# Field interactions on one core: tile 0's large fields by halves of its samples, lookups moved into its ticks

## The chip, the cores and the metric

The kernel runs on one core of one Trainium2 chip. Its metric is device time in microseconds (us), the median of several executions. The core has a matrix engine (TensorE, PE in the profile, with its weight loads as PEld), VectorE (DVE), ScalarE (ACT), GpSimd (POOL) and SyncE (SP), which issues transfers. Each engine works through its own list in order and waits on semaphores. Sixteen DMA engines serve the queues of SP, ScalarE and GpSimd. SBUF is the working memory of 128 partitions, PSUM the matrix engine's output memory.

## The reference

For each of 512 samples and 39 fields an id picks a row of 16 numbers from that field's table: e is 512 x 39 x 16. Two interaction layers follow, for each sample and each of the 16 dimensions d:

```python
z = jnp.einsum('bmd,bnd->bdmn', X0, Xi).reshape(B, D, M0 * mi)
Xi = jnp.einsum('bdp,po->bod', z, W)          # twice: W0 (39*39 x 128), W1 (39*128 x 128)
```

Both layers' outputs are summed over d and concatenated (256 numbers), 16 dense numbers are added, and a tower 272 -> 512 -> 256 -> 1 with relu gives y, 512 x 1. Six tables have 1,250 rows, thirteen 1,000, and the other twenty 12,500 or 125,000.

## The kernel before

**Tiles.** The samples are worked in four tiles of 128. Fields are reordered: first the 19 small tables, then the 20 large ones. The large ones come in by an indirect transfer on GpSimd's queue each, a *gather* (L586): 128 sample rows of 16 numbers into `emb`. There are two `emb` buffers, and tile 3 gathers also 15 of its small fields, so the gathers are 20 + 20 + 20 + 35 = 95, in order of tiles, with no other work on GpSimd.

**Lookups.** The 19 small fields of tiles 0 to 2, and 4 of tile 3, are looked up with the matrix engine, in 19 groups of one to four tables. A group is *lanes* (TensorE spreads the ids over 128 partitions, ScalarE turns them into one-hot columns in two instructions, L908 and L912), *pick* (TensorE multiplies the table with them, L1205), *mask* and *add* (VectorE zeroes the blocks that are not meant, L623, and sums, L636). Groups 0 to 5 are tile 0's, 6 to 11 tile 1's, 12 to 17 tile 2's, 18 is tile 3's.

**A tile's preparation.** *wrap* copies `emb` three times side by side into `tripled` (VectorE L674 and ScalarE L806, each its share of d), once for the small and once for the large fields. *left* transposes it (TensorE L999), *keep* copies it out as the left operand (ScalarE L815 to L818, VectorE L717 to L720), 117 rows: three times 39 fields. The right operands of a pass are the same rows rotated; SP sends them inside SBUF (L539), three transfers of 39 rows a pass (two in one of the passes), into a ring of six buffers, each as its buffer is free. In tile 0 the first two passes get their right operand from TensorE instead (*twist*, L1011), and ScalarE issues one pass's.

**Ticks.** Each tile has two halves of 64 samples and each half seven passes: 14 *ticks* a tile, 56 in all. In a tick VectorE multiplies left by right (L700 in tile 0, L694 later), and TensorE contracts the products of two ticks before with W0 (L1030). In tile 0 this is done in one float32 product; in tiles 1 to 3 ScalarE rounds the product (L825) and VectorE takes the remainder (L708), and TensorE has three cheaper products. The function `schedule` (L171) writes all engines' lists from one list of steps: into each tick it puts *fillers*, with a budget of cost: the second layer's turns (L1040, L1111) and grams (L1132), its sum over fields (L1149), and the tower (L1159 to L1178). `PREPARE_AT` (L77) says in which tick of a tile the next one's wrap begins: tick 8 of tile 0 for tile 1, 6 and 9 for tiles 2 and 3.

**The beginning.** `early_steps` (L116) puts 14 of the 19 lookup groups and nearly all lanes ahead of the first tick; `pick_steps` (L136) places the other five groups one in two ticks. TensorE makes idle transposes in its waits there (`turn_idly`, L980). The first tick waits for tile 0's whole left operand, and so for its 20 gathers. SP's list begins with the ids, the constants, the small tables, the first-layer weights (`pair_w`, folded by VectorE at L642), W1 (2.5 MB) and the tower's weights; then come the right operands.

## Time and profile before

| what | us |
| --- | --- |
| median of 3 runs | 238.47 (238.24 to 239.7) |
| the profiled execution | 237.21 |
| its span | 235.4 |
| PE busy | 215.6 (92%) |
| DVE busy | 167.4 (71%) |
| ACT busy | 121.2 (52%) |
| POOL busy | 122.1 (52%) |

The span is what the profile's times count in; the execution's own time is 1.81 us more. Busy times are unions of an engine's instructions; an engine can be idle because it waits for another one, and whether that costs anything is read from the timelines and the chain of waits, which follows back from the last instruction what released what. Two views are used most: busy time by stretches of the span, and timelines of one engine.

### The profile page before, as it was taken

Reading aid. Unit: us, or ns where it says so; the run is one execution under the profiler, and the core shown is the slowest. Engines: PE = TensorE matmul, PEld = TensorE weight load, DVE = VectorE, ACT = ScalarE, POOL = GpSimd, SP = SyncE. Lnnn points to the kernel's source line nnn. Section 1 sums busy time; section 2 is a strip of 40 time slices with the busy share of each in tenths; the row PEclk is TensorE's granted clock in tenths of the full one; section 3 lists DMA queues with packets and bytes.
Section 4 is the critical chain, followed back from the end, with each engine's and each line's share of the span. In section 5 each row is a group of like instructions: output and inputs, shape, how many; then the busy total and the mean of one; then the engine's idle time right before and its main releaser. Section 6 shows DMA issues by size and latency. Waiting matters only on the chain.

```text
span 235.4 us, 4656 instructions
## 1 busy us (share of the span) xinstructions
PE 215.6 (92%) x1723; PEld 168.7 (72%) x1723; DVE 167.4 (71%) x200; ACT 121.2 (52%) x218; POOL 122.1 (52%) x99
## 2 busy tenths in 40 slices
PE   1979989989969899999999999987799999989996
PEld 1867865444635479898867889876477989767895
DVE  3499876689789988769789846568888948573101
ACT  3667655302323975176757714667658306844202
POOL 4777777777778988788878888710000000000000
PEclk9999999999999999999999999999979999999999
DMA  4999716777566566656666661002656663000000
GB/s 89 298 263 279 224 6 173 194 179 194 162 167 178 168 169 193 181 169 187 174 190 171 175 177 42 7 3 74 186 162 189 192 180 113 1 0 0 3 3 0
DMA packets 16186, 32.46 MB, mean 138 GB/s; under 512 B 5015, under 2 KB 7740, under 8 KB 16164
## 3 DMA queue, kind: packets, MB, share of 16 engines
q1 hardware_dynamic: 12968, 30.90, 45.5%
q0 software_dynamic: 3040, 0.78, 3.4%
q10 hardware_dynamic: 156, 0.48, 0.8%
q8 instruction: 14, 0.23, 0.4%
q14 instruction: 8, 0.07, 0.1%
HBM read 7.39 MB, written 0.00 MB: 31 GB/s over the span
## 4 chain that ended last, share of the span: by engine, by line
PE 61%; DVE 9%; DMA 8%; POOL 8%; issue 6%; SPq 4%; ACT 3%; DVEq 0%; ACTq 0%
PE sums L1030 26%; PE top_bank L1149 15%; POOL emb L586 8%; PE wides L1132 7%; DMA right<-left 6%; SPq L539 4%; PE turn_bank L1040 3%; DVE prod_lo L708 2%; DVE prod L700 2%; PE turn_bank L1111 2%; PE top_bank L1162 1%; PE top_bank L1170 1%; PE top_bank L1159 1%; DVE prod L694 1%; DMA emb<-tbl,ids_sb 1%
## 5 line engine op out<-in xcount | busy, mean ns | idle before, releaser
L586 POOL DMA_INDIRECT emb<-tbl,ids_sb x95 | 121.9, 1283 | 31.3 <-issue 28.7
L708 DVE TENSOR_TENSOR prod_lo<-prod,prod_hi 117x1024 fp32r<-117x1024 f32 (+1 forms) x42 | 51.1, 1219 | 7.6 <-ACT prod_hi L825 6.8
L694 DVE TENSOR_TENSOR prod<-left,right 117x1024 f32<-117x1024 f32 (+1 forms) x42 | 51.2, 1220 | 4.7 <-DMA right<-left 4.6
L825 ACT CAST prod_hi<-prod 117x1024 fp32r<-117x1024 f32 (+1 forms) x42 | 44.3, 1062 | 15.7 <-PE sums L1030 8.5
L1030 PE MATMUL sums<-prod_hi,pair_hi 117*128 117x512 f32 (+1 forms) x84 | 37.4, 445 | 4.1 <-DVE prod_lo L708 2.3
L1149 PEld LDWEIGHTS top_bank<-gram,w_sb 128*128 128x128 f32 x312 | 36.2, 192 | 2.3 <-issue 1.7
L1149 PE MATMUL top_bank<-gram,w_sb 128*128 128x128 f32 x312 | 37.5, 277 | 0.2 <-DVE gram L749 0.2
L1030 PE MATMUL sums<-prod_lo,pair_hi 117*128 117x512 f32 (+1 forms) x84 | 33.7, 401 | 0.0
L1030 PE MATMUL sums<-prod_hi,pair_lo 117*128 117x512 f32 (+1 forms) x84 | 33.6, 400 | 0.0
L864 ACT COPY gram<-wides 128x320 f32<-128x320 f32 x60 | 21.3, 438 | 13.5 <-PE wides L1132 13.5
L1030 PE MATMUL sums<-prod,x 117*128 117x512 f32 (+1 forms) x56 | 26.6, 602 | 1.3 <-DVE prod L700 0.8
L835 ACT COPY x<-sums 128x512 f32<-128x512 f32 x16 | 9.3, 587 | 30.4 <-PE sums L1030 30.3
L1030 PEld LDWEIGHTS sums<-prod_hi,pair_hi 117*128 117x128 f32 (+1 forms) x84 | 16.1, 192 | 9.7 <-issue 5.8
L1132 PEld LDWEIGHTS wides<-blocks,turned 32*128 32x128 f32 x512 | 15.8, 186 | 10.0 <-issue 7.8
L1132 PE MATMUL wides<-blocks,turned 32*128 32x80 f32 x512 | 18.1, 278 | 3.4 <-DVE left L720 1.9
L700 DVE TENSOR_TENSOR prod<-left,right 117x512 f32<-117x512 f32 (+1 forms) x24 | 15.6, 688 | 6.6 <-DMA right<-left 5.5
L1030 PEld LDWEIGHTS sums<-prod_lo,pair_hi 117*128 117x128 f32 (+1 forms) x84 | 16.1, 191 | 3.8
L1030 PEld LDWEIGHTS sums<-prod_hi,pair_lo 117*128 117x128 f32 (+1 forms) x84 | 16.2, 192 | 1.9
L636 DVE TENSOR_REDUCE emb<-gram 128x64 f32<-128x512 f32 (+2 forms) x19 | 17.0, 899 | 0.3
L1030 PEld LDWEIGHTS sums<-prod,x 117*128 117x128 f32 (+1 forms) x56 | 9.7, 189 | 10.2 <-issue 10.0
L731 DVE TENSOR_TENSOR blocks<-turn_bank,same_sb 128x624 f32<-128x624 f32 x8 | 6.4, 804 | 10.6 <-PE turn_bank L1111 10.6
L843 ACT COPY turned<-turn_bank 128x512 f32<-128x512 f32 x14 | 8.5, 605 | 5.4 <-PE turn_bank L1040 5.4
(120 smaller groups left out, 237.8 us busy)
## 6 DMA issues: line engine op xcount, KB each, us to landing
right<-left SPq DMA_DIRECT2D x152, 156.0 KB
emb<-tbl,ids_sb POOLq DMA_INDIRECT x95
gram<-small SPq DMA_DIRECT2D x3, 256.0 KB, 5.6
wt<-W_top SPq DMA_DIRECT2D x1, 768.0 KB
wt<-W_top SPq DMA_DIRECT2D x1, 512.0 KB
gram<-small SPq DMA_DIRECT2D x2, 240.0 KB, 3.4
right<-left ACTq DMA_DIRECT2D x3, 156.0 KB
x<-W_pairs SPq DMA_DIRECT2D x1, 409.5 KB
```

The lines of the kernel that those rows point to most:

```text
L539: engine.dma_start(right[r % RING][j * FIELDS:(j + 1) * FIELDS, :], left[t % 2][first:first + FIELDS, half(s)]).then_inc(right_in[r % RING ...
L586: nc.gpsimd.indirect_dma_start(emb[t % 2][:, f, :], None, tables[f], bass.IndirectOffsetOnAxis(ap=ids_sb[:, t, f:f + 1], axis=0)).then_inc ...
L636: nc.vector.tensor_reduce(emb[t % 2][:, f:f + n, :], by_block(picked_flat[i % PICKED], i).rearrange("b f h d -> b f d h"), mybir.AxisListT ...
L694: nc.vector.tensor_tensor(to[rows, :], left[t % 2][rows, half(h)], factor[rows, :], ALU.mult).then_inc(products_ready, 1)
L700: nc.vector.tensor_tensor(to[rows, cols], left[t % 2][rows, quad_columns(HALVES * h + part)], factor[rows, cols], ALU.mult).then_inc(produ ...
L708: nc.vector.tensor_tensor(prod_lo[n % LOS][rows, :], prod[n % PRODS][rows, :], prod_hi[n % HIS][rows, :].bitcast(F32), ALU.subtract).then_ ...
L825: copy(prod_hi[n % HIS][rows, :], prod[n % PRODS][rows, :]).then_inc(hi_ready, 1)
L835: copy(x1[:, quad_columns(q)], sums[:, part * BANK:(part + 1) * BANK]).then_inc(x1_out, 1)
L864: last = copy(*gram_out(s, g, h))
L1030: last = mm(sums[:, cols], weights[rows, k, :], moving, start=(i == 0 and at == 0), stop=(i == PASSES - 1 and at == len(terms) - 1))
L1132: last = mm(wides[g][:, first:first + cols], turned[n % 2][rows, c, :], blocks[rows, n % 2, c, :, :].rearrange("p b m -> p (b m)"), start= ...
L1149: last = mm(top_bank[:, 0:TILE], w1_sb[:, m, :], gram[t % 2][:, m, :], start=(m == 0), stop=(m == FIELDS - 1))
```

## The change

**Gathers.** Tile 0's 20 large fields become 10 pairs. The host lays the tables of field j and field j + 10 behind one another, and a gather's 128 rows are 64 samples of the one field and the same 64 samples of the other. Ten gathers bring the first half of tile 0's samples, ten more the second half, into `second_pairs`; the index offsets are added by one VectorE instruction. A transfer inside SBUF by SP then moves the half that has landed in the wrong 64 partitions (`moved`). The number of gathers stays 95.

**Tile 0's left operand** is made by halves of samples: wrap, left and keep of the first half before tick 0, those of the second half in ticks 4 to 6. Each half's keep is one copy on ScalarE and one on VectorE.

**Lookups.** Of the 19 groups, 8 stay ahead of tick 0 (tile 0's and two of tile 1's). The other 11 follow one a tick from tick 1, their lanes and one-hot columns too. Lanes then use one PSUM bank.

**Order.** Tile 1's preparation moves from tick 8 to tick 11, both wraps in one tick; the rounding of the weights (`highs`) to tick 7. W1's load moves from SP to ScalarE's queue, behind the third comparison. SP sends all right operands. The idle transposes become two times ten.

```diff
-LEAD_GROUPS, LEAD_ADDED = 2 * PICK_GROUPS + 2, 2 * PICK_GROUPS + 1
-LEAD_LANES = 2 * PICK_GROUPS + 3
-PICK_TICKS = 2
-PICKS_FROM, BLOCKS_AT = 2, 3
-FIRST_IDLE_TURNS, IDLE_TURNS, LEFT_IDLE_TURNS = 10, 8, 6
-IDLE_AFTER = (8, 11, 12, 13)
+LEAD_GROUPS = PICK_GROUPS + 2
+LEAD_LANES = LEAD_GROUPS + 2
+PICKS_FROM, BLOCKS_AT = 1, 3
+PAIRS = 10
+MOVE_BEHIND = 5
+HALF_AT, HIGHS_AT = 4, 7
+FIRST_IDLE_TURNS, IDLE_TURNS = 10, 10
 
 PICK_ROWS = 64
 
-ACT_RIGHTS = (5,)
+W1_BEHIND = 2
 
 COPY_D = 10
 
 PRODS, HIS, LOS = 3, 3, 3
 RING = 6
 REMAINDER_LAG, LAG = 1, 2
-PREPARE_AT = {1: 8, 2: 6, 3: 9}
+PREPARE_AT = {1: 11, 2: 6, 3: 9}
...
-    return ([(0.0, 1, [("wrap", t, part, 0)]) for part in range(2)]
+    return ([(0.0, 0 if t == 1 and part == 0 else 1, [("wrap", t, part, 0)]) for part in range(2)]
...
+    first = PICK_GROUPS
+    steps = [("lanes", first, 0, 0), ("lanes", first + 1, 0, 0), ("pick", first, 0, 0), ("mask", first, 0, 0)]
+    steps += [("lanes", first + 2, 0, 0), ("pick", first + 1, 0, 0), ("idle", 0, 0, 0), ("wrap", 0, 0, 0), ("mask", first + 1, 0, 0)]
+    steps += [("lanes", first + 3, 0, 0), ("idle", 0, 1, 0), ("fold", 0, 0, 0), ("wrap", 0, 1, 0), ("left", 0, 0, 0), ("keep", 0, 0, 0)]
+    steps += [("add", first, 0, 0)] + [("twist", 0, i, 0) for i in range(TWISTED)]
+    return steps + [("add", first + 1, 0, 0)]
...
+    for kind, first, lag in (("lanes", LEAD_LANES, 0), ("pick", LEAD_GROUPS, 0), ("mask", LEAD_GROUPS, 0), ("add", LEAD_GROUPS, 1)):
+        if 0 <= at - lag < ALL_GROUPS - first:
+            steps.append((kind, first + at - lag, 0, 0))
...
+def half_steps(at):
...
+    return {HALF_AT: [("wrap", 0, 1, 1)], HALF_AT + 1: [("wrap", 0, 0, 1), ("left", 0, 1, 0)], HALF_AT + 2: [("keep", 0, 1, 0)]}.get(at, [])
...
+        steps += half_steps(at) + pick_steps(at - PICKS_FROM)
...
+            return (turn_bank, top_bank)[i % 2 if i < LEAD_GROUPS else 0]
...
+        def first_left_part(h, e):
+            rows, ds = slice(h * HALF_B, (h + 1) * HALF_B), slice(e * WIDE_D, (e + 1) * WIDE_D)
+            return (left[0][:, :].rearrange("r (b d) -> r b d", d=DIM)[:, rows, ds],
+                    first_wide(h)[0:ROWS, e * BANK:(e + 1) * BANK].rearrange("r (d b) -> r b d", b=HALF_B))
+        def first_wide(h):
+            return wides[1 - h]
...
+        def first_part(part, h, ds):
+            rows = slice(h * HALF_B, (h + 1) * HALF_B)
+            fs = slice(0, n_small + PAIRS) if part == 0 else slice(n_small + PAIRS, FIELDS)
+            of = emb[0][rows, fs, :] if part == 0 or h == 0 else second_pairs[rows, :, :]
+            to = tripled[rows, :, :].rearrange("b d (c f) -> b d c f", c=BLOCKS)[:, ds, :, fs]
+            n = fs.stop - fs.start
+            return to, of.rearrange("b f d -> b d f")[:, ds, :].unsqueeze(2).to_broadcast([HALF_B, ds.stop - ds.start, BLOCKS, n])
+        def wait_first(engine, part, h):
+            engine.wait_ge(pairs_gathered[h], 16 * PAIRS)
+            if part == 0:
+                engine.wait_ge(small_picked, PICK_GROUPS)
+            if part != h:
+                engine.wait_ge(moved[h], 16)
...
-            sp.dma_start(ids_sb[:, :, :], ids.rearrange("(t p) f -> p t f", p=TILE)).then_inc(ids_in, 16)
+            sp.dma_start(pair_ids_sb[:, :, :], pair_ids).then_inc(pair_ids_in, 16)
             sp.dma_start(pick_ids_sb[:, :], pick_ids).then_inc(pick_ids_in, 16)
             sp.dma_start(lane_block_sb[:, :], lane_block).then_inc(lane_block_in, 16)
             sp.dma_start(eye_sb[:, :], eye).then_inc(eye_in, 16)
+            sp.dma_start(ids_sb[:, :, :], ids.rearrange("(t p) f -> p t f", p=TILE)).then_inc(ids_in, 16)
...
-            sp.dma_start(w1_sb[:, :, :], W1.rearrange("(m n) o -> n m o", n=MAPS)).then_inc(w1_in, 16)
+            firsts, seconds = slice(n_small, n_small + PAIRS), slice(n_small + PAIRS, FIELDS)
+            sp.wait_ge(pairs_gathered[0], 16 * PAIRS)
+            sp.dma_start(emb[0][0:HALF_B, seconds, :], emb[0][HALF_B:TILE, firsts, :]).then_inc(moved[0], 16)
...
+            wait_left_half(sp, 0, 0)
+            for i in range(TWISTED, PASSES):
+                if i == MOVE_BEHIND:
+                    sp.wait_ge(moved[0], 16)
+                    sp.wait_ge(pairs_gathered[1], 16 * PAIRS)
+                    sp.dma_start(emb[0][HALF_B:TILE, firsts, :], second_pairs[0:HALF_B, :, :]).then_inc(moved[1], 16)
+                send_right(sp, 0, 0, i)
...
+            pool.wait_ge(pair_ids_ready, 1)
+            for h in range(HALVES):
+                for j in range(PAIRS):
+                    at = h * PAIRS + j
+                    nc.gpsimd.indirect_dma_start(
+                        second_pairs[:, j, :] if h else emb[0][:, n_small + j, :], None, pair_tables[j],
+                        bass.IndirectOffsetOnAxis(ap=pair_at[:, at:at + 1], axis=0)).then_inc(pairs_gathered[h], 16)
             pool.wait_ge(ids_in, 16)
-            for t in range(TILES):
+            for t in range(1, TILES):
...
+            nc.vector.tensor_tensor(pair_at[:, :], pair_ids_sb[:, 0, :], pair_ids_sb[:, 1, :], ALU.add).then_inc(pair_ids_ready, 1)
...
+                if i == W1_BEHIND:
+                    act.dma_start(w1_sb[:, :, :], W1.rearrange("(m n) o -> n m o", n=MAPS)).then_inc(w1_in, 16)
...
+            def fill_first_left(s):
+                h = s[2]
+                for ready in tripled_ready:
+                    pe.wait_ge(ready, 2 * (h + 1))
+                if h == 0:
+                    pe.wait_ge(picks_out, PICK_GROUPS)
                 else:
-                    bank, turns = pick_bank(IDLE_AFTER[0] - 1), IDLE_TURNS
-                    pe.wait_ge(small_picked, IDLE_AFTER[s[2]])
-                for at in range(turns):
-                    transpose(bank[:, at % QUAD * TILE:(at % QUAD + 1) * TILE], eye_sb[:, :], eye_sb[:, :])
+                    pe.wait_ge(products_ready, products_done(0))
+                rows = slice(h * HALF_B, (h + 1) * HALF_B)
+                for at in range(DIM):
+                    last = transpose(first_wide(h)[0:ROWS, at * HALF_B:(at + 1) * HALF_B], tripled[rows, at, :], eye_sb[rows, rows])
+                last.then_inc(first_full, 1)
...
+                if i > LEAD_GROUPS:
+                    pe.wait_ge(apart_ready, i)
+                if fills_ahead.get(i):
+                    pe.wait_ge(turn_out, fills_ahead[i])
...
+    pair_tables = [np.concatenate([tables[f], tables[f + PAIRS]]) for f in firsts]
+    pair_ids = np.zeros((TILE, 2, HALVES, PAIRS), np.int32)
+    for h in range(HALVES):
+        for j, f in enumerate(firsts):
+            samples = ids[h * HALF_B:(h + 1) * HALF_B]
+            pair_ids[:, 0, h, j] = np.concatenate([samples[:, f], samples[:, f + PAIRS]])
+            pair_ids[HALF_B:, 1, h, j] = len(tables[f])
```

**Places where the order of instructions changes.** VectorE, from its last work before tile 0's left operand to the first two products; `gram1` holds the picked columns and `prod0`, `prod1` the products. Before:

```order
L674 COPY tripled<-emb0 128x30x20
L642 TENSOR_TENSOR x1<-x1 117x896
L643 TENSOR_SCALAR x1<-x1 39x128
L623 TENSOR_TENSOR gram1<-sums,block_mask 128x480
L636 TENSOR_REDUCE emb0<-gram1 128x48
L717 COPY left0<-wides1 117x64x8
L718 COPY left0<-wides1 117x64x8
L700 TENSOR_TENSOR prod0<-left0,wides0 78x512 x2
L700 TENSOR_TENSOR prod1<-left0,wides1 117x512 x2
```

Now:

```order
L693 TENSOR_TENSOR gram1<-sums,block_mask 128x480
L742 COPY tripled<-emb0 64x30x29
L693 TENSOR_TENSOR gram1<-wides0,block_mask 128x480
L712 TENSOR_TENSOR x1<-x1 117x896
L713 TENSOR_SCALAR x1<-x1 39x128
L742 COPY tripled<-emb0 64x30x10
L789 COPY left0<-wides1 117x64x8
L706 TENSOR_REDUCE emb1<-gram1 128x48 x2
L773 TENSOR_TENSOR prod0<-left0,wides0 78x512 x2
L773 TENSOR_TENSOR prod1<-left0,wides1 117x512 x2
```

The copy of 20 fields for 128 samples has become two for 64 samples, of 29 and of 10 fields; one copy out instead of two, and two sums stand between it and the first product.

VectorE in the middle of tile 0's first half and at the start of its second (the products of 78 rows are the second half's first). Before:

```order
L700 TENSOR_TENSOR prod2<-left0,right3 117x512 x2
L636 TENSOR_REDUCE emb0<-gram1 128x64
L700 TENSOR_TENSOR prod0<-left0,right4 117x512 x2
L623 TENSOR_TENSOR gram1<-top_bank,block_mask 128x512
L700 TENSOR_TENSOR prod1<-left0,right5 78x512 x2
L636 TENSOR_REDUCE emb0<-gram1 128x64
L700 TENSOR_TENSOR prod2<-left0,right0 117x512 x2
```

Now, from within tick 4 to tick 7:

```order
L742 COPY tripled<-second_pairs 64x30x10
L693 TENSOR_TENSOR gram1<-top_bank,block_mask 128x128
L706 TENSOR_REDUCE emb1<-gram1 128x64
L773 TENSOR_TENSOR prod2<-left0,right3 117x512 x2
L742 COPY tripled<-emb0 64x30x29
L693 TENSOR_TENSOR gram1<-top_bank,block_mask 128x480
L706 TENSOR_REDUCE emb1<-gram1 128x16
L773 TENSOR_TENSOR prod0<-left0,right4 117x512 x2
L789 COPY left0<-wides0 117x64x8
L693 TENSOR_TENSOR gram1<-top_bank,block_mask 128x480
L706 TENSOR_REDUCE emb0<-gram1 128x48
L773 TENSOR_TENSOR prod1<-left0,right5 78x512 x2
```

A mask and a sum stand in every tick, the second half's two copies into `tripled` in ticks 4 and 5, and its copy out of `wides0` in tick 6, with one mask and one sum between it and the product of tick 7.

SP, around its first right operands. Before:

```order
L554 DMA x1<-W0_pairs 117x896
L554 DMA x1<-W0_mirror 117x896
L555 DMA w1_sb<-W1 128x39x128
L556 DMA wt1<-W_top1 128x3x512
L557 DMA wt2<-W_top2 128x4x256
L558 DMA wt3<-W_top3 128x2
L559 DMA bt1<-b_top1 128x4
L560 DMA bt2<-b_top2 128x2
L561 DMA dense_sb<-dense_t 128x512
L539 DMA right0<-left0 39x1024 x3
L539 DMA right1<-left0 39x1024 x3
```

Now:

```order
L602 DMA x1<-W0_mirror 117x896
L606 DMA emb0<-emb0 64x160
L607 DMA wt1<-W_top1 128x3x512
L608 DMA wt2<-W_top2 128x4x256
L609 DMA wt3<-W_top3 128x2
L610 DMA bt1<-b_top1 128x4
L611 DMA bt2<-b_top2 128x2
L612 DMA dense_sb<-dense_t 128x512
L586 DMA right0<-left0 39x1024 x3
L586 DMA right1<-left0 39x1024 x3
L586 DMA right2<-left0 39x1024 x3
L620 DMA emb0<-second_pairs 64x160
```

W1 has left the list, the move of the first half stands ahead of the tower's weights, and the move of the second half between the right operands of ticks 4 and 5.

## Rows read from the trace of the kernel before

**Rows 1.** The page: first line; the gathers (xcount | busy us, mean ns)

```profile
span 235.4 us, 4656 instructions
...
L586 POOL DMA_INDIRECT emb<-tbl,ids_sb x95 | 121.9, 1283 | 31.3 <-issue 28.7
```

**Rows 2.** Stretches: us, then busy us of each engine, TensorE's clock, DMA

```profile
20.00:34.30 14.30, 13.33 (x113) 11.50 (x111) 12.78 (x20) 8.97 (x17) 10.85 (x11) 1.00 0.59 164
34.30:73.80 39.50, 35.96 (x164) 19.02 (x164) 31.09 (x54) 12.02 (x22) 30.83 (x29) 1.00 0.65 173
78.00:121.00 43.00, 42.36 (x373) 35.42 (x373) 35.06 (x33) 27.42 (x48) 35.99 (x24) 1.00 0.63 179
...
150.00:171.00 21.00, 17.31 (x154) 13.34 (x152) 14.48 (x15) 13.79 (x26) 3.08 (x3) 1.00 0.28 78
171.00:176.00 5.00, 4.94 (x16) 3.77 (x16) 4.01 (x4) 2.15 (x3) 0.00 (x0) 0.66 0.54 155
```

**Rows 3.** Timeline of VectorE, tile 3's fields: start us, us, instruction

```profile
155.11 0.70 DVE L674 COPY tripled<-emb 128x600 f32<-128x600 f32 x1 [4.74 <-DMA emb<-tbl,ids_sb]
```

**Rows 4.** Timeline of GpSimd, its gathers: start us, us, instruction

```profile
3.10 1.08 POOL L586 DMA_INDIRECT emb<-tbl,ids_sb  x1 [2.66 <-DMA ids_sb<-ids]
...
14.92 0.94 POOL L586 DMA_INDIRECT emb<-tbl,ids_sb  x1 [0.30 <-issue]
...
27.71 0.95 POOL L586 DMA_INDIRECT emb<-tbl,ids_sb  x1 [0.30 <-issue]
...
74.25 2.80 POOL L586 DMA_INDIRECT emb<-tbl,ids_sb  x1 [0.30 <-issue]
77.35 6.08 POOL L586 DMA_INDIRECT emb<-tbl,ids_sb  x1 [0.31 <-issue]
...
152.74 0.94 POOL L586 DMA_INDIRECT emb<-tbl,ids_sb  x1 [0.30 <-issue]
```

**Rows 5.** Timeline of VectorE where tile 1's products begin

```profile
73.87 2.35 DVE L694 TENSOR_TENSOR prod<-left,right 78x1024 f32<-78x1024 f32 x2
...
81.40 1.21 DVE L708 TENSOR_TENSOR prod_lo<-prod,prod_hi 117x1024 fp32r<-117x1024 f32 x1
83.24 1.23 DVE L694 TENSOR_TENSOR prod<-left,right 117x1024 f32<-117x1024 f32 x1 [0.62 <-DMA right<-left]
```

**Rows 6.** Chain of waits: start us, us, piece

```profile
40.84 6.37 DMA right<-left
...
161.22 0.75 SPq L539
162.02 3.29 DMA right<-left
```

**Rows 7.** Timeline of VectorE and TensorE before the first products

```profile
16.57 1.29 DVE L636 TENSOR_REDUCE emb<-gram 128x64 f32<-128x512 f32 x2
...
30.85 2.01 PE L999 MATMUL wides<-eye_sb,tripled 128*117 128x128 f32 x16 [0.45 <-DVE tripled L674]
```

**Rows 8.** Timeline of SP, W1's issue

```profile
7.89 0.82 SPq L555 DMA_DIRECT2D w_sb<-W  x1
```

**Rows 9.** Timeline of VectorE around the first left operand

```profile
30.13 0.67 DVE L674 COPY tripled<-emb 128x600 f32<-128x600 f32 x1 [1.25 <-DMA emb<-tbl,ids_sb]
30.71 1.09 DVE L642 TENSOR_TENSOR x<-x 117x896 f32<-117x896 f32 x1
...
34.15 0.68 DVE L718 COPY left<-wides 117x512 f32<-117x512 f32 x1
35.68 1.44 DVE L700 TENSOR_TENSOR prod<-left,wides 78x512 f32<-78x512 f32 x2 [0.85 <-PE wides L1011]
```

**Rows 10.** VectorE by form, 35.6:73.8 (busy us, mean ns | idle before)

```profile
L700 DVE TENSOR_TENSOR prod<-left,right 117x512 f32<-117x512 f32 x22 | 14.2, 687 | 6.6 <-DMA right<-left 5.5 <-PE sums L1030 1.1
L636 DVE TENSOR_REDUCE emb<-gram 128x64 f32<-128x512 f32 x4 | 4.0, 1000 | 0.0
L623 DVE TENSOR_TENSOR gram<-top_bank,block_mask 128x512 f32<-128x512 f32 x4 | 2.7, 683 | 0.0
```

171 lines of the change are left out of this document (91 added, 80 removed).

## The prediction

> **What bounds the kernel now.** I read the page first: the profiled execution spans 235.4 us [rows 1] and has 237.21 us, 1.8 outside the span. The median of the runs is 238.47, so a shift of d against the profiled execution is forecast as 238.47 + d.
>
> Then the busy time by stages [rows 2]. From 78 to 121 us, tile 1, TensorE is busy 42.36 of 43.00 us: it sets the pace. From 150 to 171, where tile 3 takes over, it is busy 17.31 of 21.00 us, and from 171 to 176 its granted clock is 0.66, between its levels of 2.4 and 1.2 GHz, before it is back at 1.00. So this takeover costs 21.00 - 17.31 = 3.7 us of idle time and 5.00 x (1 - 0.66) = 1.7 us of half clock, 5.4 together.
>
> The cause is in VectorE's timeline [rows 3]: it stood idle for 4.74 us, from 150.37 to 155.11, until a gather of embeddings landed, with every later product queued behind that copy. The last gather began at 152.74 and ended at 153.68 [rows 4], 1.4 us before. From 155.11 on the rest, 80.3 us, is a fixed list of work. The gathers on GpSimd are one after another from 3.10 to 153.68, nothing lies between them but 0.3 us each. **So two paths meet at tile 3: the ticks, with 5.4 us of slack, and the 95 gathers, with none.**
>
> A gather undisturbed takes 0.94 us, one each 1.25 [rows 4]. All 95 took 121.9 [rows 1]: 121.9 - 95 x 0.94 = 32.6 us are holds. In 34.3 to 73.8 us they took 30.83/29 = 1.06 each, in 78 to 121 35.99/24 = 1.50 [rows 2]. The two longest, 2.80 and 6.08 us [rows 4], lie where VectorE begins tile 1: it ran eight instructions back to back, all but one of them reading two SBUF tiles, from 73.87 until an idle 0.62 us before 83.24 [rows 5], and the 6.08 us gather ended at 83.43, 0.81 us after that gap opened at 82.62. The gathers are held by VectorE's SBUF instructions.
>
> **The change, part by part.**
>
> *Gathers.* There are 95 before and after. Tile 0's 20 each fetch 64 samples of two fields, so the first 10 complete the first half of the samples. Such a gather has the same 128 rows of 16 numbers; I take the same 0.94 us. Its indices need a smaller load, now first on SP, and one VectorE addition; I take the start as unchanged at 3.1 (the addition could cost 0.3). The first 10 then end at 14.92 + 0.94 = 15.9 instead of the 20th at 28.7 [rows 4].
>
> *First left half.* The 20th began at 27.71 [rows 4], and the copy that waited for it at 30.13 [rows 9], 2.4 us from issue; the 10th would be in at 17.3. The new small copy inside SBUF by SP has no counterpart: 3.29 us for a right transfer on idle queues, 6.37 on full ones [rows 6] bound it; I take 3.3, nearer in size to an idle-queue transfer, so 20.6 (at most 23.7). But VectorE comes later: its sixth lookup sum ended at 16.57 + 1.29 = 17.86 [rows 7]. Ahead of it lie now one more issue on SP, the ids before the small tables, and W1's issue on ScalarE between two comparisons, 0.82 [rows 8] for this and at most that for the other; I take 1.2 for both: 19.1. Then a mask 0.64, the copy of 29 fields at 0.67 x 870/600 = 0.97, a mask 0.64, the fold 1.09 [rows 9] and an estimated 0.4 for its scaling, the copy of 10 fields 0.34: 23.2. The transposes take at most 2.0 [rows 7], half the columns as before, and the copy out 0.68 [rows 9]: the half is ready at 25.9, where both were at 34.15 + 0.68 = 34.83 [rows 9]. Two lookup sums of 1.0 now lie before the first product: 27.9 instead of 35.68 [rows 9]. **7.8 us earlier.**
>
> *The lookups in the ticks.* From first product to tile 1's first, VectorE took 73.87 - 35.68 = 38.2 us. Added in it: six groups, three full ones at 0.68 + 1.00 [rows 10], two of 480 instead of 512 columns, 1.6 each by size, one of a quarter, estimated 0.5: 8.7; the second half's copies 0.97 + 0.34 and copy out 0.68: 2.0. Sum 10.7. Gone: the 5.5 us that its products waited for right transfers [rows 10], since each tick now lasts longer than the transfers do. TensorE gets about 9 us of spreads and lookups more, with 3.5 us idle there before [rows 2]; it is then as full as VectorE and moves the sum by little.
>
> *Two new waits.* The second half is copied out in tick 6, and tick 7 needs its first right transfer, for which SP waits. At tile 3 the like took 0.75 of issue and 3.29 of landing [rows 6], so 4.1 us, of which a mask and a sum, 1.7, lie beside it: 2.4 (up to 5.1 with 6.37 for the landing). Tile 1's preparation moves from tick 8 to 11, so its left is copied out in tick 13 and its first product is in tick 14: 4.1 again, beside the 2.5 us of low weights and dense splits: 1.6 (up to 4.3). Both stop all of VectorE's queue, the next lookups included, and TensorE two ticks later.
>
> Sum: 27.9 + 38.2 + 10.7 - 5.5 + 2.4 + 1.6 = 75.3 against 73.87: **tile 1 begins 1.4 us later**. The bounds: both new waits away -4.0; both at their upper end and the first copy late, +2.7 + 2.7 + 0.5: -2.6 to +7.3. The head start is paid back inside tile 0. With 5.4 of slack the path of ticks comes out at 1.4 - 5.4 = -4.0.
>
> *The path of gathers.* At 75.3 it will have issued some 54 of them, as before at 74.25. What changes is VectorE's run: the wait before tile 1's first product, and the transfers then coming in one after another, open gaps. Held as in the mean of tile 1, the gathers of 2.80 and 6.08 would take 1.50 each, 5.9 less; with no new gaps, 0 less. I take half, 2.9. Against that stand 1.4 us more of SBUF copies in halves and denser ticks, 0.9 by choice (the rest falls beside gathers): -2.0. The later path decides: **-2.0, so 236.5 us.** The median of two ends this near is fragile; both are in the range.
>
> One rule speaks on these holds. The Trainium skill, SBUF — State Buffer, "SBUF: two separate sides", has an exclusive lock on a port pair that VectorE and GpSimd share, and the engine that is shut out is blocked until the other's instruction ends. By it a hold would end with one instruction, the gathers would get the whole 5.9 back, and the sum would be that of the first rival; the trace disagrees at 77.35, where four more began and ended before the gather got through.
>
> **Rivals.**
>
> *Both paths shorten.* No gather is held longer than the one instruction it meets; they get all 5.9 us back and stand at -5.0. Then the ticks decide, from -4.0 down to -5.0 and, with smaller waits than taken, both lower: about 234. For it: the wait ahead of tile 1 is certain, and it opens the gaps. Against: VectorE catches up after each gap and then runs as dense as before, as in [rows 5].
>
> *The gathers fall behind in tile 0, slower.* VectorE was idle 39.50 - 31.09 = 8.4 us in 34.3 to 73.8 [rows 2] and is filled there now. If its products then meet more gathers, each of the some 35 issued in tile 0's ticks is held longer than the 0.12 of now. It decides from a mean gather of 1.06 + 4.4/35 = 1.19 us, where the 2.0 are lost and 2.4 more; at 1.22, +5.6 - 2.0 = +3.6, so 242. For it: the gathers have no slack at all. Against: masks read PSUM and sums one SBUF tile, and in 20 to 34.3 us, where VectorE was busy 12.78 of 14.30 mostly with these, the gathers took 10.85/11 = 0.99 [rows 2].
>
> *The head start doesn't come.* The small copy is stuck behind W1's load and the right transfers behind the top weights', the second half likewise: each new wait at its upper bound, tile 1 at about +7. Then the ticks stand at +7 - 5.4 = +1.6, with fewer gaps from the start: 239.5.
>
> **The numbers.** Forecast -4 to +1 around 236.5: 0.46. Both shorten: 0.22. Slower by held gathers: 0.18. No head start: 0.14. About 1% is what a measurement here tells from no change: 236.1 and 240.9. Faster: 0.20 of the forecast, which straddles the bound, and all of the second case, 0.22: 0.42. Slower: 0.15 and 0.04: 0.19. Same: 0.39. The range goes from 231.8 to 242.0: below lies some 0.06 of the second case, above some 0.10 of the third.
>
> **What will show it.** The first product at 27.9 (25 to 31) and tile 1's first at 75.3 (71 to 81). VectorE waiting for right transfers of 2 to 5 us before ticks 7 and 14. A mean gather below 1.19 us in tile 0's ticks, none of 6 us behind. The last gather ends near 151.7, and VectorE's wait ahead of it is 1 to 4 us. TensorE's idle time between tiles 2 and 3 below 3.7 us. It is wrong if tile 1 begins by 70 us, if the last gather ends outside 148 to 155, or if another stage than tile 3's start takes or gives more than 2 us.

## The result and the profile after

The changed kernel takes 256.32 us, median of 4 runs (256.02 to 256.87), against 239.08 for the kernel before in the same comparison: a ratio of 1.0773, 95% interval 1.0715 to 1.0832. It is slower by some 18 us, where 236.5 was forecast and 242.0 was the upper end of the range. Its profiled execution took 256.58 us. Some executions of a kernel come out over 1.5% longer, at a lower granted clock: the medians hold them, the ratios and their intervals leave them out.

The page of the changed kernel answers to [rows 1]. The digits of PEclk are the granted clock in 40 slices of 6.4 us each:

```profile
span 254.8 us, 4672 instructions
...
PEclk9999579959859995999999999999997999999999
...
L654 POOL DMA_INDIRECT emb<-tbl,ids_sb x75 | 90.5, 1207 | 22.9 <-issue 22.6
L693 DVE TENSOR_TENSOR gram<-top_bank,block_mask 128x512 f32<-128x512 f32 (+2 forms) x11 | 6.7, 612 | 15.1 <-PE top_bank L1298 15.0
```

Three stretches are cut at the first product and at tile 1's first product. First the changed kernel (us, busy us of each engine, TensorE's granted clock, DMA share, GB/s), in which the sum is 254.8:

```profile
0.00:31.91 31.91, 21.96 (x132) 18.01 (x133) 16.86 (x30) 15.12 (x26) 22.77 (x26) 0.88 0.79 220
31.91:92.74 60.83, 55.31 (x282) 32.05 (x280) 40.48 (x68) 21.47 (x39) 47.41 (x45) 0.87 0.40 106
92.74:254.80 162.06, 150.66 (x1308) 126.32 (x1308) 111.17 (x105) 86.48 (x156) 41.77 (x30) 0.97 0.42 118
```

The same three stretches in the kernel before, in the same columns:

```profile
0.00:35.68 35.68, 27.99 (x211) 23.38 (x212) 25.90 (x43) 22.57 (x39) 25.15 (x30) 1.00 0.72 192
35.68:73.87 38.19, 34.83 (x165) 18.58 (x163) 30.60 (x53) 10.68 (x20) 29.95 (x28) 1.00 0.67 179
73.87:235.40 161.53, 152.76 (x1352) 126.76 (x1352) 110.90 (x105) 87.98 (x160) 67.02 (x43) 0.99 0.41 116
```

The start is 3.8 us shorter, tile 0's ticks are 22.6 longer, everything behind is 0.5 longer: +19.4. So the loss lies in tile 0's ticks, and two things stand out there. TensorE's mean clock is 0.87, and the waits, filtered to that stretch (us in total, times, longest), are above all those of two engines for each other:

```profile
DVE gram L693 <- PE top_bank L1298: 15.0, 8, 4.4
DVE prod L773 <- PE wides L1103: 2.5, 4, 0.9
DVE prod L773 <- DMA right<-left: 1.3, 1, 1.3
```

```profile
PE sums L1122 <- DVE prod_lo L781: 6.1, 1, 6.1
PE wides L1070 <- DVE tripled L742: 3.1, 1, 3.1
PE turn_bank L1284 <- DVE blocks L805: 2.1, 1, 2.1
```

(The second list is TensorE's, up to 100 us.) In the kernel before, VectorE's waits were above all for right transfers, 5.5 us [rows 10], and none for a lookup. The 3.1 us wait can be followed in the timelines. TensorE, around tick 5 (start us, us, instruction, idle before it):

```profile
45.48 1.88 PE L1122 MATMUL sums<-prod,x 117*128 117x512 f32 x4
50.50 1.85 PE L1070 MATMUL wides<-eye_sb,tripled 64*117 64x64 f32 x13 [3.14 <-DVE tripled L742]
...
54.62 3.62 PE L1122 MATMUL sums<-prod,x 117*128 117x512 f32 x4
```

VectorE in the same place:

```profile
48.24 1.28 DVE L773 TENSOR_TENSOR prod<-left,right 117x512 f32<-117x512 f32 x2
49.55 0.89 DVE L742 COPY tripled<-emb 64x870 f32<-64x870 f32 x1
54.87 0.66 DVE L693 TENSOR_TENSOR gram<-top_bank,block_mask 128x480 f32<-128x480 f32 x1 [4.42 <-PE top_bank L1298]
```

TensorE has the second half's transposes in its queue ahead of the next lookup, and waits for a copy that stands behind a product on VectorE. Then VectorE waits 4.42 us for that lookup, which comes after the transposes. From 51.8 us on the granted clock is at half for 6.8 us, and the contraction of one tick takes 3.62 us in place of 1.88. The clock was at half, 1.2 GHz, from 24.5 to 34.7, 51.8 to 58.7, 68.9 to 75.7, 96.2 to 103.0 and 191.8 to 195.2 us, 34.1 us together. The first of these began inside a wait of TensorE of 2.84 us, the second and third behind waits of 3.14 and 2.05 us, the fourth inside the one of 6.08 us. In the kernel before it was at half for 3.4 us, from 171.9 [rows 2].

### The profile page after: what moved, and what is told of

The parts are those of the page before. It is cut to its first block, busy times and chain, and to the rows that moved or that the text cites. A ratio compares the mean times of both kernels' runs of the same rounds, so it can differ in the third digit from the quotient of the medians.

```text
span 254.8 us, 4672 instructions
## 1 busy us (share of the span) xinstructions
PE 227.9 (89%) x1721; PEld 176.4 (69%) x1721; DVE 168.5 (66%) x203; ACT 123.1 (48%) x221; POOL 112.0 (44%) x99
## 4 chain that ended last, share of the span: by engine, by line
PE 53%; DVE 5%; issue 3%; DMA 3%; SPq 2%; ACT 1%; DVEq 0%; ACTq 0%
PE sums L1122 21%; PE top_bank L1241 14%; PE wides L1224 6%; PE turn_bank L1132 3%; DMA right<-left 3%; SPq L586 2%; DVE prod_lo L781 1%; PE wides L1091 1%; PE top_bank L1254 1%; PE turn_bank L1203 1%; PE top_bank L1262 1%; PE top_bank L1251 1%; DVE prod L773 1%; PE turn_bank L1152 1%; PE wides L1187 1%
## 5 line engine op out<-in xcount | busy, mean ns | idle before, releaser
L654 POOL DMA_INDIRECT emb<-tbl,ids_sb x75 | 90.5, 1207 | 22.9 <-issue 22.6
L903 ACT CAST prod_hi<-prod 117x1024 fp32r<-117x1024 f32 (+1 forms) x42 | 44.2, 1067 | 22.8 <-DVE prod L767 13.1
L1122 PE MATMUL sums<-prod_hi,pair_hi 117*128 117x512 f32 (+1 forms) x84 | 38.1, 454 | 9.1 <-DVE prod_lo L781 8.7
L1122 PE MATMUL sums<-prod_hi,pair_lo 117*128 117x512 f32 (+1 forms) x84 | 34.2, 408 | 0.0
L1122 PE MATMUL sums<-prod,x 117*128 117x512 f32 (+1 forms) x56 | 30.0, 665 | 0.0
L913 ACT COPY x<-sums 128x512 f32<-128x512 f32 x16 | 9.3, 587 | 22.7 <-PE sums L1122 22.6
L986 ACT ACTIVATE h<-turn_bank,lane_block_sb 128x512 f32<-128x512 f32 (+1 forms) x10 | 6.6, 656 | 25.1 <-PE turn_bank L1284 25.1
L693 DVE TENSOR_TENSOR gram<-top_bank,block_mask 128x512 f32<-128x512 f32 (+2 forms) x11 | 6.7, 612 | 15.1 <-PE top_bank L1298 15.0
L1122 PEld LDWEIGHTS sums<-prod,x 117*128 117x128 f32 (+1 forms) x56 | 10.8, 211 | 8.5 <-issue 8.3
```

Source lines behind the costliest of these rows:

```text
L654: nc.gpsimd.indirect_dma_start(emb[t % 2][:, f, :], None, tables[f], bass.IndirectOffsetOnAxis(ap=ids_sb[:, t, f:f + 1], axis=0)).then_inc ...
L903: copy(prod_hi[n % HIS][rows, :], prod[n % PRODS][rows, :]).then_inc(hi_ready, 1)
L913: copy(x1[:, quad_columns(q)], sums[:, part * BANK:(part + 1) * BANK]).then_inc(x1_out, 1)
L1122: last = mm(sums[:, cols], weights[rows, k, :], moving, start=(i == 0 and at == 0), stop=(i == PASSES - 1 and at == len(terms) - 1))
```

## Experiments

All spans below are of one profiled execution each; times are medians, ratios are to the kernel before on the same chip. The experiments ran on four chips: e1 to e4, e5 to e8, e9 to e12 and e13 to e15 on one each. Across chips the ratios count beside the times. "First" is the first product, "ticks" from there to tile 1's first product, "rest" from there to the end.

```
run              median  ratio [95%]              span   first  ticks  rest   clock in ticks
before             -     1                        235.4  35.68  38.19  161.53  1.00
the change       256.32  1.0773 [1.0715, 1.0832]  254.8  31.91  60.83  162.06  0.87
e1_thin          249.54  1.0434 [1.0339, 1.0528]  249.0  32.25  52.45  164.30  0.83
e2_warm          255.67  1.0678 [1.0572, 1.0783]  254.0  29.77  60.47  163.76  0.91
e3_order         262.34  1.1050 [1.0959, 1.1141]  256.5  31.59  62.50  162.41  0.88
e4_halves        248.87  1.0435 [1.0320, 1.0551]  245.8  31.06  52.25  162.49  0.90
e5_look          243.65  1.0230 [1.0128, 1.0331]  240.2  36.22  44.48  159.50  1.00
e6_fill          239.80  1.0037 [0.9985, 1.0088]  237.9  35.66  39.91  162.33  1.00
e7_prep          250.15  1.0478 [1.0393, 1.0564]  248.2  30.51  58.03  159.66  0.85
e8_best1         240.78  1.0104 [1.0012, 1.0196]  238.1  31.22  44.79  162.09  0.96
e9_warm2         246.77  1.0424 [1.0270, 1.0578]  245.1  30.78  53.44  160.88  0.93
e10_half2        243.90  1.0316 [1.0128, 1.0504]  242.3  32.25  50.67  159.38  0.93
e11_w1           251.27  1.0660 [1.0511, 1.0809]  248.3  29.50  59.24  159.56  0.84
e12_best2        243.64  (no interval)            239.9  31.53  45.49  162.88  0.92
e13_skip_best    239.47  1.0040 [0.9982, 1.0098]  238.7  31.66  45.42  161.62  0.92
e14_skip_before  237.98  0.9881 [0.9729, 1.0033]  236.4  36.67  36.96  162.77  1.00
e15_look11       251.52  1.0503 [1.0387, 1.0618]  249.1  37.49  47.50  164.11  1.00
```

### First round: amount, clock or order

My first theory (A) was that TensorE's work is the cost: it was busy 34.83 of 38.19 us in the ticks before. The rivals: the chain of waits (B), and the clock (C).

**e1_thin** cuts each lookup in the ticks to one field, in pick, lanes, compare, mask and add alike:

```
-                for p in range(g.start, g.stop):
+                for p in range(g.start, g.stop if i < LEAD_GROUPS else g.start + 1):
...
+                if i >= LEAD_GROUPS:
+                    nc.vector.tensor_copy(emb[t % 2][:, f:f + n, :], picked_flat[i % PICKED][:, 0:DIM].unsqueeze(1).to_broadcast([TILE, n, DIM])).then_inc(small_picked, 1)
```

> The changed kernel, in which each of the 11 lookups in tile 0's ticks keeps its steps and semaphores but does one field instead of three or four: one lanes matmul and one pick matmul of up to four, and an add that copies 16 columns to all fields. It leaves out the lookups of the other fields of tiles 1 and 2. Theory A (TensorE's work in the ticks is the cost: it was busy 34.8 of 38.2 us there before, 55.3 of 60.8 us now, and 12.8 + 3.6 us of that are picks and lanes): three quarters of about 16 us go, less what still waits, so about 244 us (241 to 247). Theory B (the waits of the chain mask, pick, mask are the cost, not the amount): matmuls get shorter but the chain of semaphores stays, about 251 us. Theory C (TensorE's clock at half, 34 us of the span): the dips stay, so no more than half of A's gain, about 250 us.

249.5 us (the row above is of the slowest of four executions, 251.1 us, and only a rough one). Three quarters of the picks and lanes are worth 7 us, not 12. A is too large, B and C both fit.

**e2_warm** puts idle transposes on TensorE:

```
+WARM = {4: 6, 5: 8, 9: 6, 15: 16}
...
+        if at in WARM:
+            steps.append(("warm", at, WARM[at], 0))
```

> The changed kernel with idle transposes on TensorE where it newly waits: 6 in tick 4, 8 ahead of the second half's left in tick 5, 6 in tick 9, 16 ahead of tile 1's first contract. Everything is computed. Theory C: the granted clock stays at 1.00 from 40 us on, the 6.8 us stretches at half in the ticks and at tile 1's start (20.5 us of them) go, each worth half its length less the transposes' own time: about 248 us. Theory A: the work is what counts; a clock at full would take at most 3 us off, 253 us. Theory B: the transposes stand in the way of the chain, 256 to 258 us.

255.7 us, nothing gained. But the clock was not held either (0.91 in the ticks for 0.87), so this run does not decide on C. The transposes covered the wait in tick 5, and the clock then stayed up, but inside the next wait it dropped for 10.2 us, from 61.9 on. Its TensorE timeline, where the lanes of tick 8 wait for VectorE to empty the one bank that they write, and a contraction that takes 3.62 us:

```profile
57.17 1.98 PE L1138 MATMUL sums<-prod,x 117*128 117x512 f32 x4
63.16 0.26 PE L1300 MATMUL turn_bank<-lane_id,eye_bf 64*128 64x128 bf16 x1 [4.01 <-DVE blocks L810]
...
65.22 3.62 PE L1138 MATMUL sums<-prod,x 78*128 78x512 f32 x4
```

**e3_order** turns one line round:

```
-        steps += half_steps(at) + pick_steps(at - PICKS_FROM)
+        steps += pick_steps(at - PICKS_FROM) + half_steps(at)
```

> The changed kernel with one line turned round: in each tick the lookup's steps stand ahead of the second half's steps, on all engines, so TensorE does lanes and pick of tick 5 before it waits 3.14 us for the second half's copies. Everything is computed. Theory B: the 3.14 us wait, VectorE's 4.42 us wait for that pick and the 6.8 us stretch at half clock after it go: about 251 us. Theory A: TensorE has the same work to do, some 2 us off, 254.5 us. Theory C: as B if the clock stays up, otherwise no change.

262.3 us, and no execution under 258.4, to which the row above belongs: slower than any theory had it. The waits moved and grew. VectorE's timeline shows what follows the second half's copy now:

```profile
50.47 1.29 DVE L773 TENSOR_TENSOR prod<-left,right 117x512 f32<-117x512 f32 x2
58.73 0.66 DVE L693 TENSOR_TENSOR gram<-top_bank,block_mask 128x480 f32<-128x480 f32 x1 [6.96 <-PE top_bank L1298]
...
60.18 0.68 DVE L789 COPY left<-wides 117x512 f32<-117x512 f32 x1
65.15 1.29 DVE L773 TENSOR_TENSOR prod<-left,right 78x512 f32<-78x512 f32 x2 [4.29 <-DMA right<-left]
```

The lookup of tick 6 stands behind transposes and contraction on TensorE, the copy-out of the second left stands behind that lookup's mask on VectorE, and the transfers of the second half behind the copy-out. From one product to the next 14.7 us pass. This points to the date of the second half's copy-out, more than to which of the two engines waits; e10_half2 tests it.

**e4_halves** keeps the halves and moves tile 1's lookups and all lanes back ahead of the first product (the lanes have two banks again, and the fold stands behind the twist):

```
-LEAD_GROUPS = PICK_GROUPS + 2
-LEAD_LANES = LEAD_GROUPS + 2
-PICKS_FROM, BLOCKS_AT = 1, 3
+LEAD_GROUPS = 2 * PICK_GROUPS
+LEAD_LANES = LEAD_GROUPS + 1
+PICKS_FROM, BLOCKS_AT = 5, 3
```

> Tile 0's large fields by halves as in the changed kernel, but tile 1's lookups all ahead of the first product and every lanes matmul ahead of it too, as before; tile 2's 7 lookups stand in ticks 5 to 12. Everything is computed. Theory A: the ticks lose 4 of 11 picks and all lanes, 4.7 + 3.6 us of TensorE's busy time, and the first product comes 2 to 4 us later than the changed kernel's 31.9: about 249 us (246 to 252). Theory B: the chain is shorter by 4 links, 253 us. Theory C: fewer waits at the start keep the clock up, 248 us; if the dips stay, 254 us. If the half-wise start were itself the loss, it would stay at 256 us.

248.9 us, with the first product at 31.06, not later than in the change. The four lookups more ahead of it, and the lanes, cost the start nothing; they fit into what it waits for anyway. In the ticks they, with the lanes' one bank, had cost 8.6 us of span (60.83 to 52.25).

### Second round: the parts apart

**e5_look** is the kernel before with the lookups moved as in the change and nothing else (8 groups ahead of the first product, the change's lookup steps and its one bank for lanes):

```
-    for kind, lag in (("pick", 0), ("mask", 0), ("add", 1)):
-        n, rest = divmod(at - lag, PICK_TICKS)
+    for kind, first, lag in (("lanes", LEAD_LANES, 0), ("pick", LEAD_GROUPS, 0), ("mask", LEAD_GROUPS, 0), ("add", LEAD_GROUPS, 1)):
```

> The kernel before with the lookups alone moved as the change moves them: 8 groups ahead of the first product and 11 picks, masks, adds and their lanes in tile 0's ticks; tile 0's large fields still come whole, by 20 gathers, and tile 1 is prepared from tick 8 as before. Everything is computed. Theory A (TensorE's added work in the ticks): the first product stays near 35 us, the ticks grow from 38.2 us to 50 to 53 us (12 us more picks and lanes on a TensorE that is 91% busy), so about 251 us. Theory of the prediction (only VectorE's added 10.7 us less the 5.5 us of waits count): 243 us. If the halves were the loss and not the lookups: 239 us.

243.7 us. The ticks grew by 6.3 us, at full clock throughout. **Theory A had the amount too large**, 12 us, but not the engine. The stretch of the ticks, and what VectorE waited for most in it:

```profile
36.22:80.70 44.48, 42.40 (x222) 24.17 (x220) 38.47 (x65) 18.04 (x33) 34.74 (x32) 1.00 0.57 155
```

```profile
DVE gram L618 <- PE top_bank L1201: 4.4, 5, 1.6
```

TensorE is busy 42.40 of 44.48 us, 7.6 more than before, where it had 3.4 us idle. VectorE's waits for transfers went from 5.5 to 0.8 us, as the prediction had it, but 4.4 us of waits for lookups came in their place. That 243 us was expected by the prediction's counting, and nearly came, is luck: the expectation took in the halves' 2.0 us of VectorE's work, which this kernel doesn't have. Without it the count gives 3.2 us, half of the 6.3.

**e6_fill** asks for TensorE's room in the kernel before:

```
+        if 2 <= at <= 8:
+            steps.append(("fill", at, 8, 0))
```

> The kernel before with 8 idle transposes more on TensorE in each of the seven ticks 2 to 8 of tile 0, 56 in all, about 1.0 us a tick (8 took 1.04 us in the run with idle transposes). Nothing else is moved and everything is computed. It measures how much room TensorE has in the ticks. Theory A (no room: busy 34.8 of 38.2 us): 4 to 7 us longer, about 243.5 us. Theory of the prediction (TensorE's load moves the sum by little, VectorE and the transfers set the ticks): at most 1 us longer, 239 us.

239.8 us, within 1% of before. The ticks are 1.7 us longer:

```profile
35.66:75.57 39.91, 39.91 (x217) 24.41 (x215) 30.39 (x53) 10.69 (x20) 31.37 (x29) 1.00 0.64 174
```

The 56 transposes raised TensorE's busy time by 5.1 us. Of these 3.4 went into the idle time that was there, and TensorE is now busy throughout. Busy 34.83 of 38.19 us was not yet the bound, but the room was those 3.4 us and no more.

**e7_prep** is the change with one number put back, and **e15_look11** is e5_look with that number, and both wraps in one tick, as in the change:

```
-PREPARE_AT = {1: 11, 2: 6, 3: 9}
+PREPARE_AT = {1: 8, 2: 6, 3: 9}
```

> The changed kernel with one number put back: tile 1 is prepared from tick 8, as before, and not from tick 11. Everything is computed. Theory D (the late preparation is what leaves TensorE 6.1 us without work at tile 1's start, with 6.8 us at half clock behind it): 4 to 6 us shorter than the changed kernel, about 251.5 us. Theory A: the same work has to pass TensorE before tile 1's first product, so the wait only moves: 0 to 2 us shorter, 255 us.

> The kernel before with the lookups alone moved (243.7 us) and tile 1 prepared from tick 11 as in the change, not from tick 8. Everything is computed. Theory D (the late preparation costs by itself): 4 to 6.5 us more than with tick 8, about 249 us, with TensorE idle for some 6 us ahead of tile 1's first contract. If it costs only beside the halves, whose steps push tick 11 back: 0 to 2 us more, 245 us.

250.2 us against the change's 256.3, and 251.5 against e5_look's 243.7. The late preparation costs 6 to 7 us beside the halves (by medians and by ratios) and 6.5 to 8 without them. (In e15 1.3 us of this are a first product later at 37.49, which that number does not explain.) TensorE's timeline of e15_look11, at tile 1's first contraction:

```profile
82.73 1.98 PE L1025 MATMUL sums<-prod,x 117*128 117x512 f32 x4
90.91 0.76 PE L1025 MATMUL sums<-prod_hi,pair_hi 78*128 78x512 f32 x1 [6.19 <-DVE prod_lo L703]
91.47 0.63 PE L1025 MATMUL sums<-prod_hi,pair_lo 78*128 78x512 f32 x1
```

The clock is at half from 87.3 us for 10.2 us, and these matmuls take 0.63 us where they take 0.40 in e5_look, which has no such wait. The change has the same wait, 6.08 us before 98.49.

**e8_best1** is e4_halves with tile 1 prepared from tick 8, the second half one tick earlier, and idle transposes (also 4 ahead of the twist and 6 behind it):

```
+PREPARE_AT = {1: 8, 2: 6, 3: 9}
+HALF_AT, HIGHS_AT = 3, 7
+MOVE_BEHIND = 3
+WARM = {15: 12}
```

> The run with tile 1's lookups and all lanes ahead of the first product (245.8 us of span), and in addition: tile 1 prepared from tick 8, the second half's steps one tick earlier (ticks 3 to 5), its move two transfers earlier in SyncE's queue, and idle transposes on TensorE (4 before and 6 behind the twist, 12 ahead of tile 1's first contract). Everything is computed. If the remaining loss there is late steps and the clock: the ticks fall from 52.3 us to about 42 and the whole to 237 to 240 us, level with the kernel before. If it is the amount of TensorE's work (47.3 us busy at a mean clock of 0.90, 42.6 us at full): about 243 us.

240.8 us, 1.0104 of before: nearly all of the loss is gone with every piece of the halves kept, but it is no better than before.

### Third round: the halves in the ticks

e5_look and e7_prep differ by the halves (and the small shift of one preparation step): first product 5.7 us sooner, ticks 13.6 us longer, of them 17.0 us at half clock where e5_look has none. Clock (C) or waits and late steps (E)?

**e9_warm2** is e7_prep with `WARM = {5: 22, 8: 22}`.

> The changed kernel with tile 1 prepared from tick 8 (the run at 250.2 us), and on TensorE 22 idle transposes ahead of the second half's left in tick 5 and 22 ahead of the lanes in tick 8, where it waited 3.15 and 2.84 us and the clock fell to half right behind (48.5 to 55.3 us, 65.6 to 75.8 us). 22 take about 2.6 us at full clock. Everything is computed. Theory C (the clock is what the halves cost in the ticks): the granted clock in the ticks stays at 1.00, 17 us at half go, 8 us come back, about 243 us. Theory E (the waits themselves, VectorE and TensorE waiting for each other in turn, are the cost, and the clock follows): no more than 2 us, 248 to 250 us.

246.8 us, between the two. 44 transposes brought the clock in the ticks from 0.85 to 0.93, the ticks from 58.0 to 53.4 us and the span from 248.2 to 245.1. (By the ratios, each to the kernel before on its own chip, the gain is 1.3 us only, and their intervals overlap; all four executions of e9, up to 247.38, lie below all four of e7, from 249.41.)

**e10_half2** is e7_prep with two numbers changed:

```
-MOVE_BEHIND = 5
-HALF_AT, HIGHS_AT = 4, 7
+MOVE_BEHIND = 3
+HALF_AT, HIGHS_AT = 2, 7
```

> The changed kernel with tile 1 prepared from tick 8 (250.2 us), and the second half's copies, left and keep two ticks earlier (ticks 2 to 4 instead of 4 to 6), its move two transfers earlier in SyncE's queue. Everything is computed. Theory E: TensorE no longer waits 3.15 us in tick 5 for copies that stand behind VectorE's products, and the second half's first transfer no longer comes late: ticks 4 to 6 us shorter, about 245 us. If the second half's data is what is late (its last gather is issued at 28.6 us and its move takes 4.5 us), the wait moves to tick 3 and nothing is won: 249 to 251 us.

243.9 us. That is 6.3 less by the medians, 5.9 by the spans and 3.9 by the ratios, whose intervals overlap; all four executions, up to 245.44, lie below all of e7. It brings the clock back too, with no transposes: 0.93, in the ticks behind 40 us only one stretch of 3.4 us at half. TensorE's wait in the timeline is now 2.12 us and comes while fewer steps hang on it:

```profile
40.86 1.88 PE L1122 MATMUL sums<-prod,x 117*128 117x512 f32 x4
44.87 1.66 PE L1070 MATMUL wides<-eye_sb,tripled 64*117 64x64 f32 x13 [2.12 <-DVE tripled L742]
```

E gets more than C: **the halves' steps stood too late in the ticks**. VectorE's waits for lookups in the ticks fell from 14.3 to 8.1 us. What clock and waits each cost cannot be cleanly parted, since the clock falls with the waits; what e9 gained with the steps left in their ticks, 3.1 us of span, is what these runs show for the clock. The ticks are still 6.2 us longer than in e5_look (50.67 for 44.48), of which VectorE's own work for the second half is 1.6; the rest was not taken apart.

**e11_w1** issues W1's load from SP behind the first half's move:

```
-                    act.dma_start(w1_sb[:, :, :], W1.rearrange("(m n) o -> n m o", n=MAPS)).then_inc(w1_in, 16)
+            sp.dma_start(w1_sb[:, :, :], W1.rearrange("(m n) o -> n m o", n=MAPS)).then_inc(w1_in, 16)
```

> The changed kernel with tile 1 prepared from tick 8 (250.2 us), and W1's load (2.5 MB) not from ScalarE's queue at about 11 us but in SyncE's behind the first half's move. Everything is computed. If W1's load is what made the tenth gather land 5.8 us after its issue and the move take 3.3 us: the first half stands in its place 4 us sooner and the first product starts at 27 to 28 us instead of 30.5, of which the whole keeps at most the same 3 us, 247 to 250 us. If another load in the queue or the gathers' own landing is the cause: first product at 30 to 31.5 us and no change of the whole.

First product at 29.50 instead of 30.51, the whole at 251.3. The copy that waited for the tenth gather came 1.2 us sooner (20.07 for 21.25 us) and no longer waited for it, so W1's load holds the gathers by at least that. It isn't the 4 us I looked for.

**e12_best2** is e8_best1 with the last two lanes groups in ticks 2 and 3 and `WARM = {}`. **e13_skip_best** and **e14_skip_before** leave out 8 gathers of tile 3, in e12_best2 and in the kernel before:

```
-                    if f in picked_fields[t]:
+                    if f in picked_fields[t] or (t == TILES - 1 and f >= FIELDS - 8):
```

> The best run so far (240.8 us: tile 1's lookups ahead of the first product, tile 1 prepared from tick 8, second half in ticks 3 to 5) with the lanes of the last two groups moved behind the first two contracts, where they held the first contract back by 2.2 us and VectorE's fourth product by 3.0 us, and without the 12 idle transposes ahead of tile 1. Everything is computed. If the ticks set the end: 2 to 3 us shorter, 238 us, level with the kernel before. If GpSimd's gathers set it there (the last ended at 157.0 us of its span against 153.7 in the kernel before, and VectorE waited 10.4 us for gathers): no change, 240.5 us, although tile 1 starts 2 to 3 us sooner.

> The last run (first product at 31.5 us, 239.9 us of span) without 8 of tile 3's 35 gathers: their fields keep what tile 1 left in the buffer, so tile 3's large fields are in part not looked up. Theory G (GpSimd's gathers, the last of which ended at 159.2 us there, hold back the gain of an earlier start): the gathers end 8 times 1.25 us or 10 us sooner, and the whole comes 3 to 5 us down, to 235.5 to 237 us of span, more than the same edit gives in the kernel before. Theory H (tile 1 starts at 77.0 us instead of 73.9, and that alone sets the end): down no more than in the kernel before, by about 1 to 2 us.

> The kernel before without 8 of tile 3's 35 gathers, beside the run above; their fields keep what tile 1 left in the buffer. VectorE waited 4.7 us for the last gather there, but TensorE was idle for 3.7 us only around it, and in the run of the change, where that gather came 10 us early, it was still idle for 1.8 to 2.3 us. So both theories expect 1 to 2 us down, 234 to 234.5 us of span.

e12 is not faster than e8 (its executions lie at 240.95, 241.74, 245.53 and 247.48, e8's from 239.87 to 241.88), and it doesn't answer its question: tile 1 began at 77.0, not sooner than e8's 76.0, with the clock at half from 44.2 to 51.0, for 6.8 us where e8 had 3.4. Without the 8 gathers the span came down by 1.2 us in e13, measured on another chip than e12, and went up by 1.0 in e14. e13 is level with the kernel before (1.0040), but e12 has no ratio to set that against. **Whether the gathers keep e8 and e12 from gaining is left open**, and these runs exclude neither theory. What is plain in both e8 and e12 is that the ticks of tile 0 take 45 us and not 38.2, which outweighs a first product 4 us sooner.

## Why the prediction was wrong

The spans give a sum by parts: 235.4, lookups alone 240.2 (+4.8), halves with tile 1 prepared from tick 8 248.2 (+8.0), preparation from tick 11 254.8 (+6.6). Of the +8.0, 5.9 go when the halves' steps stand two ticks earlier (242.3).

- **First product 27.9, 7.8 us earlier: half of it came,** 31.91, 3.8 earlier. The 29-field copy was put at 19.7 and came at 21.53, having waited 1.95 us for the tenth gather. This landed 6.8 us after it began at 14.73, not 2.4 as in the row of before: a landing taken at a time of light traffic, 28 GB/s, for one among 284 GB/s. The move inside SBUF took the 3.3 us that were chosen. The transposes took 3.38 us and the twist 5.96 (3.63 before), with the clock at half from 24.5 us on, inside a wait of 2.84. In e7_prep, with the same instructions up to there and the clock at full, the transposes took 1.82. The first product of the six other kernels with this start came between 29.77 and 32.25 us. The prediction took every duration of TensorE at full clock, though it emptied TensorE ahead of that place.
- **The lookups, +8.7 less 5.5 of transfer waits, 3.2: half of the cost was missing.** Alone they cost 6.3 us in the ticks, 4.8 to 5.5 of the whole (e5_look). The transfer waits went as forecast, but TensorE, which "moves the sum by little", kept VectorE waiting 4.4 us for lookups. TensorE got 7.6 us of work for 3.4 of idle time.
- **The second half, +2.0 of work and a wait of 2.4, 4.4 together: the step that failed.** It cost 13.6 us where it stood (58.03 against 44.48). The wait ahead of tick 7 was 1.30 us as transfers count it. VectorE's waits for lookups, a term that the sum doesn't have, were 14.3 us in e7_prep and 15.0 in the change. What was not costed is that the transposes hold TensorE's queue, with lanes, pick and contraction behind them, and that VectorE's next mask hangs on that pick: two in-order queues that wait for each other in turn, with half clock behind each wait. So "moves the sum by little" was wrong of TensorE's amount of work, by e5_look, and more so of its order, by e10_half2.
- **Preparation from tick 11, 1.6 us (up to 4.3): mis-sized.** VectorE's own wait was 2.00 us and another of 1.35, close to it. But TensorE stood for 6.08 us, from the last contraction of tile 0 to the first remainder of tile 1, with 6.8 us at half behind it: 6 to 8 us in e7 and e15. The wait was costed on the engine that waits and not on the one two ticks behind.
- **Slack of 5.4 us in the path of ticks: too large.** Where nothing else changed behind tile 1's start, the rest took 159.5 instead of 161.5 us (e5_look, e7_prep, e10_half2): 2.0 us were to be had. (e14_skip_before, with 8 gathers fewer, shows none of it, 162.77.) What holds the other 3.4 of idle time and half clock at the takeover no run shows.
- **The path of gathers, -2.0 and deciding: it did not decide.** The last gather was issued at 142.40, 10.3 us sooner than before, and none was held for more than 4.25 us. A mean gather in the ticks took 47.41/45 = 1.05 us, under the 1.19 of the slower rival, so that was not what happened. Nor was the third rival: of its loads in the queues e11_w1 shows 1.2 us, and it had tile 1 begin at about +7, not +19. What did happen was missing among the rivals.

The marks that were set showed it: the first product at 31.91, outside 25 to 31, tile 1 at 92.74, far outside 71 to 81, and the last gather outside 148 to 155.

## What to carry to other kernels

A step that is moved into a pipeline of two engines with queues in order costs what stands behind it on both, so follow the wait one engine further: who waits for the waiting one. Then ask at every new idle time of TensorE what the matmuls behind it would take at the lower clock. And a late date can be tested with one number: e7_prep and e10_half2 gave back 6.6 and 5.9 us of span, where filling the waits with idle work gave 3.1. Finally, count the idle time of every engine that gets more work: 3.4 us of it were all the room that TensorE had.
